# Running a per-batch LoRA product to its end before the heads' up and down products, in groups of eight units

**Profiler page.** One profiled execution on the slowest core, in us unless ns is written; L12 is line 12 of the kernel. 1 busy time (PEld: TensorE's weight loads), 2 busy tenths in 40 slices (PEclk: granted clock), 3 DMA queues, 4 the chain that ended last, 5 costly groups with the idle time before them and its releaser, 6 DMA issues.

```text
span 295.2 us, 4358 instructions
## 1 busy us (share of the span) xinstructions
PE 289.7 (98%) x1694; PEld 215.7 (73%) x1694; DVE 180.7 (61%) x211; ACT 159.9 (54%) x179; POOL 96.7 (33%) x92
## 2 busy tenths in 40 slices
PE   8999999999999999999999999999999999999994
PEld 7788888888898838887488865888468985444441
DVE  3599778689778455973659636686446623343333
ACT  5555454367764368344584265822853207777750
POOL 3000000048752027630627006702473405222234
PEclk9999999999999999999999999999999999999999
DMA  6999999999998947799476983876752854421335
GB/s 200 344 362 409 420 402 422 417 339 352 378 375 280 405 168 269 247 366 405 138 244 200 357 303 118 312 237 200 251 190 79 293 181 125 122 71 71 144 142 213
DMA packets 23699, 77.87 MB, mean 264 GB/s; under 512 B 2688, under 2 KB 11264, under 8 KB 18816
## 3 DMA queue, kind: packets, MB, share of 16 engines
q1 hardware_dynamic: 7056, 43.39, 39.0%
q0 software_dynamic: 7488, 25.18, 25.0%
q10 hardware_dynamic: 9136, 9.05, 8.9%
HBM read 60.82 MB, written 16.78 MB: 263 GB/s over the span
## 4 chain that ended last, share of the span: by engine, by line
PE 94%; DMA 2%; SPq 1%; POOL 1%; issue 1%; DVE 0%; ACT 0%; POOLq 0%; DVEq 0%
PE ps L637 38%; PE ps L643 19%; PE ps L696 19%; PE ps L672 6%; PE ps L675 5%; PE ps L678 5%; DMA w_raw<-w 2%; PE ps L606 1%; SPq L251 1%; POOL out_late L319 1%; PE ps L611 1%; SPq L223 1%; DVE w_raw L528 0%; ACT w_hi L429 0%; SPq L257 0%
## 5 line engine op out<-in xcount | busy, mean ns | idle before, releaser
L637 PE MATMUL ps<-x_pair,w_hi 128*128 128x512 f32 x480 | 115.1, 392 | 0.0
L637 PEld LDWEIGHTS ps<-x_pair,w_hi 128*128 128x128 f32 x480 | 88.1, 188 | 19.0 <-issue 1.8
L381 ACT ACTIVATE w_hi<-w_raw 128x1024 fp32r<-128x1024 f32 x58 | 58.4, 1058 | 61.9 <-PE ps L643 44.1
L415 ACT ACTIVATE hidden<-ps 128x1024 f32<-128x1024 f32 x64 | 61.6, 1029 | 54.9 <-PE ps L678 46.5
L490 DVE TENSOR_TENSOR w_lo<-w_raw,w_hi 128x1024 fp32r<-128x1024 f32 x60 | 71.0, 1221 | 11.7 <-ACT w_hi L381 11.0
L292 POOL DMA_INDIRECT t_raw<-y_rows,idx x32 | 33.7, 1054 | 114.6 <-DMA y_rows<-y_out 81.7
L643 PEld LDWEIGHTS ps<-x_pair,w_lo 128*128 128x128 f32 x480 | 61.5, 191 | 2.3
L643 PE MATMUL ps<-x_pair,w_lo 128*128 128x256 f32 x480 | 62.2, 283 | 0.0
L696 PE MATMUL ps<-hidden,down_sb 128*64 128x512 f32 (+1 forms) x264 | 57.4, 583 | 0.0
L518 DVE TENSOR_REDUCE y_out<-ps 128x256 f32<-128x512 f32 x64 | 42.9, 687 | 21.9 <-PE ps L643 20.0
L510 DVE TENSOR_TENSOR t_lo<-t_raw,t_hi 128x512 fp32r<-128x512 f32 x32 | 21.7, 695 | 47.8 <-ACT t_hi L405 42.5
(11 more groups left out here) (29 smaller groups left out, 119.6 us busy)
## 6 DMA issues: line engine op xcount, KB each, us to landing
w_raw<-w SPq DMA_DIRECT2D x29, 1024.0 KB
y_rows<-y_out ACTq DMA_DIRECT2D x32, 256.0 KB
x_raw<-x_cols SPq DMA_DIRECT2D x7, 1024.0 KB
w_raw<-w SPq DMA_DIRECT2D x4, 256.0 KB, 4.7
w_raw<-w SPq DMA_DIRECT2D x2, 512.0 KB, 8.1
hidden<-up SPq DMA_DIRECT2D x1, 1024.0 KB, 12.8
down_sb<-down SPq DMA_DIRECT2D x1, 1024.0 KB, 13.5
w_raw<-w SPq DMA_DIRECT2D x2, 384.0 KB, 7.0
```

Source lines behind the costliest of these rows:

```text
L381: nc.scalar.activation(w_hi[:, g % WS, k, :], w_raw[:, g % WRAW, k, :], ACT.Copy).then_inc(w_hi_done, 1)
L415: nc.scalar.activation(hidden[:, f % HS, m, :, :], up_banks(f, m)[:, :, :], ACT.Gelu).then_inc(gelu_done, 1)
L637: nc.tensor.matmul(y_bank(g, o), w_hi[:, ws, k, col], x_pair[:, xs, k, :, :], start=(k == 0), stop=False)
```

**Starting point.**

| | before |
|---|---|
| median of 3 runs | 296.39 us (296.34 to 296.70) |
| profiled execution: time / span | 297.15 us / 295.2 us |
| granted clock of TensorE | 0.998 |
| PE busy | 289.7 us (98%), 1694 matmuls |
| DVE busy | 180.7 us (61%) |
| ACT busy | 159.9 us (54%) |
| POOL busy | 96.7 us (33%) |
| moved by DMA | 77.87 MB |

**Task.**

```python
# x: [8, 256, 1024] f32; weight: [16, 1024, 1024]; up: [16, 64, 256]; down: [16, 256, 64]
w = weight[itok_B_0_15]                       # one adapter per batch element
y = einsum('bsi,boi->bso', x, w)              # the first product
t = y.reshape(2048, 1024)[:, perm].reshape(2048, 16, 64)
t = einsum('bhd,hdm->bhm', t, up)
t = gelu(t, approximate=False)
t = einsum('bhm,hmd->bhd', t, down)
out = x + t.reshape(2048, 1024)[:, argsort(perm)].reshape(8, 256, 1024)
```

**Modification.** TensorE runs all 32 units of the first product, then four groups of eight up units and eight down units. Up unit parts go round the four double banks; of the 16 parts of a group ACT takes 12 from PSUM with gelu, and DVE copies four (2, 5, 8, 11) to hidden, where ACT applies gelu in place later. hidden grows to eight units (HS = 8) and lies in the memory of x_pair, w_hi and w_lo, which are done by then. t_raw has 16 places instead of 6, t_lo is written over t_raw, and t_hi has 8 places. Splitting of the first eight t blocks happens beside the last 16 units of the first product. GpSimd gathers 8 blocks of t, 10 of x rows and 8 more of t during the first product. The output of the late half is one tensor with the early half, written by one scatter per unit.

```diff
-YS, TG, SS, HS, XR = 4, 6, 2, 4, 9
+YS, TG, SS, HS, XR = 4, 16, 8, 8, 10
+PAIR, BANKS = 2, 4
+GROUP = 8
+COPIED = (2, 5, 8, 11)
...
+        with ExitStack() as before_split:
+            t_raw = before_split.enter_context(nc.sbuf_tensor("t_raw", [P, TG, TOK], F32))
+        t_lo = sb("t_lo", [P, TG, TOK], F32R)
...
+        with ExitStack() as first_product:
+            x_pair = first_product.enter_context(nc.sbuf_tensor("x_pair", [P, XS, KT, 2, S], F32R))
+            w_hi = first_product.enter_context(nc.sbuf_tensor("w_hi", [P, WS, KT, OU], F32R))
+            w_lo = first_product.enter_context(nc.sbuf_tensor("w_lo", [P, WS, KT, OU], F32R))
         hidden = sb("hidden", [P, HS, MT, 2, TOK], F32)
...
# GpSimd
+            for f in range(FU):
+                gather_t(f)
+            for f in range(XR):
+                gather_rows(f)
+            for f in range(FU, TG):
+                gather_t(f)
+            for b in range(FU):
+                gather_late_rows(b)
+            for j in range(GROUPS):
+                for f in range(TG + GROUP * j, TG + GROUP * (j + 1)):
                     if f < NF:
                         gather_t(f)
+                for f in range(GROUP * j, GROUP * (j + 1)):
+                    scatter(f)
+                if j == 0:
+                    for f in range(XR, LATE):
                         gather_rows(f)
...
# ScalarE
+            for j in range(GROUPS):
+                gelu(j, 0)
+                if j == 0:
+                    y_park(NL - 1)
+                gelu(j, 1)
+                gelu(j, 3)
...
+                gelu(j, 12)
+                gelu_in_place(j, 2)
+                gelu(j, 13)
+                gelu_in_place(j, 5)
+                gelu(j, 14)
+                gelu(j, 15)
+                gelu_in_place(j, 8)
+                gelu_in_place(j, 11)
+                if j + 1 < GROUPS:
+                    for f in range(GROUP * (j + 1), GROUP * (j + 2)):
+                        t_high(f)
...
# VectorE
+            def up_copy(j, h):
+                dve.wait_ge(up_done, PARTS * j + h + 1)
+                nc.vector.tensor_copy(hidden[:, h // MT, h % MT, :, :], up_banks(h)[:, :, :]).then_inc(up_copied, 1)
...
+            for j in range(GROUPS):
+                for h in COPIED:
+                    up_copy(j, h)
...
# TensorE
+                    h = MT * (f % GROUP) + m
+                    if h >= BANKS:
+                        up_banks_free(j, h - BANKS)
+                    elif j == 0:
+                        pe.wait_ge(y_summed, OT * (NL - BANKS + h + 1))
+                    else:
+                        pe.wait_ge(added, GROUP * (j - 1) + 2 * (h + 1))
+                    acc = up_banks(h)
...
+            for g in range(PAIR, NL):
+                lora_unit(g)
+            for j in range(GROUPS):
+                for f in range(GROUP * j, GROUP * (j + 1)):
                     up_unit(f)
-                for f in units(p - 1):
+                for f in range(GROUP * j, GROUP * (j + 1)):
                     down_unit(f)
```

More of the change, by code:

```diff
@@ L42 @@
 HALF_PIECE = 2
-LAST_PAIR = 1
 APART = 1
@@ L54, with build @@
 WRAW, WS, XS = 4, 2, 2
-YS, TG, SS, HS, XR = 4, 6, 2, 4, 9
[L60 to L65, removed]
+YS, TG, SS, HS, XR = 4, 16, 8, 8, 10
+PAIR, BANKS = 2, 4
+GROUP = 8
+GROUPS = NF // GROUP
+PARTS = GROUP * MT
+COPIED = (2, 5, 8, 11)
+GELU_PLACE = {0: 0, 1: 1, 3: 2, 4: 3, 6: 4, 7: 5, 9: 6, 10: 7, 12: 8, 2: 9, 13: 10, 5: 11, 14: 12, 15: 13, 8: 14, 11: 15}
+UP_UNITS = (16, 17)
 UP_HEADS = FU // len(UP_UNITS)
-UP_AFTER, DOWN_AFTER = 7, 9
+UP_AFTER, DOWN_AFTER = 12, 15
+UP_AT = 8
+T_FROM = 16
 LATE = NF // 2
-LATE_BLOCKS = {3: (0, 1), 4: (2, 3, 4, 5, 6, 7)}
-SPLIT_BLOCKS = (FU - 2, FU - 1)
-def build(nc, x_cols, x_rows, x_late, w, up, down, perm, ids, out_rows, out_late):
+def build(nc, x_cols, x_rows, x_late, w, up, down, perm, ids, out_rows):
     y_rows = nc.dram_tensor("y_rows", [CH * D, TOK], F32, kind="Internal").ap()
@@ L107, in build @@
         y_out = sb("y_out", [P, YS, OT, S], F32)
-        t_raw = sb("t_raw", [P, TG, TOK], F32)
         t_hi = sb("t_hi", [P, SS, TOK], F32R)
-        t_lo = sb("t_lo", [P, SS, TOK], F32R)
+        rows = sb("rows", [P, XR, TOK], F32)
+        with ExitStack() as before_split:
[5 more added lines that the diff above has]
+            w_lo = first_product.enter_context(nc.sbuf_tensor("w_lo", [P, WS, KT, OU], F32R))
         hidden = sb("hidden", [P, HS, MT, 2, TOK], F32)
-        rows = sb("rows", [P, XR, TOK], F32)
+        x_hi, x_lo = x_pair[:, :, :, 0, :], x_pair[:, :, :, 1, :]
         ones = rows[:, 0, 0:P]
         late_rows = w_raw.rearrange("p w k o -> p (w k o)").rearrange("p (f t) -> p f t", t=2 * TOK)
-        up_raw = hidden[:, 0, :, :, :].rearrange("p m h t -> p (m h t)").rearrange("p (f m) -> p f m", f=FU)
-        ps = [pb(f"ps{i}", [P, 2, TOK]) for i in range(4)]
+        up_raw = t_raw[:, UP_AT:UP_AT + FU * M // TOK, :].rearrange("p s t -> p (s t)").rearrange("p (f m) -> p f m", f=FU)
+        ps = [pb(f"ps{i}", [P, 2, TOK]) for i in range(BANKS)]
         perm_in = sem("perm_in")
@@ L164, in build @@
         up_done = sem("up_done")
+        up_copied = sem("up_copied")
         gelu_done = sem("gelu_done")
@@ L175, in row_place, with up_banks, gelus_to, copies_to @@
             return late_rows[:, f % FU, late_half(f)] if f >= LATE else rows[:, f % XR, :]
[L177 to L200, removed]
-        def y_bank(g, o):
-            q = g // QUAD
-            return ps[2 * ((q + g % QUAD // 2 + (q == LEAD)) % 2) + g % 2][:, o, :].rearrange("p (c s) -> p c s", c=2)
+        def y_bank(g, o):
+            return ps[g % BANKS][:, o, :].rearrange("p (c s) -> p c s", c=2)
+        def up_banks(h):
+            return ps[h % BANKS]
+        def gelus_to(j, h):
+            return PARTS * j + GELU_PLACE[h] + 1
+        def copies_to(j, h):
+            return len(COPIED) * j + COPIED.index(h) + 1
         def token_parts(f):
@@ L212, in down_place @@
             if n == 1:
-                return ps[LAST_PAIR][:, 0, 0:S]
-            return down_bank(f)[:, token_parts(f)[0]]
+                return ps[0][:, 0, 0:S]
+            return ps[f % GROUP // 2][:, f % 2, :][:, token_parts(f)[0]]
         def w_landed(g):
@@ L276, in _ @@
                 nc.gpsimd.tensor_scalar(idx[:, chunk, :], idx[:, 0, :], D * chunk, None, ALU.add).then_inc(idx_ready, 1)
-            for half in range(2):
-                nc.gpsimd.tensor_scalar(idx_late[:, half, :], idx[:, 0, :], 2, half, ALU.mult, ALU.add).then_inc(idx_ready, 1)
-            pool.wait_ge(idx_ready, CH - 1 + 2)
+            pool.wait_ge(idx_ready, CH - 1)
             def rows_of(f):
@@ L289, in gather_t @@
                         pool.wait_ge(y_parked[s], 16 * (LU // YS) * (chunk + 1))
+                if f == UP_AT:
+                    pool.wait_ge(up_lo_done, len(UP_UNITS))
                 if f >= TG:
-                    pool.wait_ge(t_lo_done, f - TG + 1)
+                    pool.wait_ge(up_done, MT * (f - TG + 1))
                 nc.gpsimd.indirect_dma_start(t_raw[:, f % TG, :], None, y_rows[0:D * (chunk + 1), :],
@@ L306, in gather_late_rows @@
                 pool.wait_ge(w_lo_done, 2 * (g - PAIR + 1))
[L307 removed]
+                block_rows = bass.IndirectOffsetOnAxis(ap=idx[:, 0, b:b + 1], axis=0)
+                nc.gpsimd.indirect_dma_start(late_rows[:, b, :], None, x_late, block_rows).then_inc(late_rows_in[b], 16)
             def scatter(f):
                 pool.wait_ge(added, f + 1)
[L311 removed]
@@ L313, in scatter_late @@
[L313 to L323, removed]
@@ L325, in gather_t_pair @@
-            def gather_t_pair(p):
-                for f in units(p):
+                written = out_written[f % XR] if f < LATE else late_out_written
+                nc.gpsimd.indirect_dma_start(out_rows, rows_of(f), row_place(f), None).then_inc(written, 16)
+            for f in range(FU):
[6 more added lines that the diff above has]
+                gather_late_rows(b)
@@ L327, in gather_t_pair @@
+            for j in range(GROUPS):
+                for f in range(TG + GROUP * j, TG + GROUP * (j + 1)):
                     if f < NF:
                         gather_t(f)
[L330 to L353, removed]
-                        gather_rows(f)
-                for b in LATE_BLOCKS.get(k, ()):
-                    gather_late_rows(b)
@@ L357, in _ @@
-            for p in range(2 * BLOCKS + 2, PAIRS + 4):
-                gather_t_pair(p)
-                scatter_pair(p - 4)
+                for f in range(GROUP * j, GROUP * (j + 1)):
+                    scatter(f)
+                if j == 0:
+                    for f in range(XR, LATE):
+                        gather_rows(f)
             for s in range(XR):
                 pool.wait_ge(out_written[s], 16 * ((LATE - 1 - s) // XR + 1))
-            pool.wait_ge(late_out_written, 16 * (FU + len(SPLIT_BLOCKS)))
+            pool.wait_ge(late_out_written, 16 * (NF - LATE))
```

(210 more changed lines are left out.)

9 lines of the change are left out of this document (1 added, 8 removed).

**Predicted.** TensorE, busy 98% of the span, was taken as the bound; 12 x 0.22 + 5 x 0.24 = 3.8 us off, near 3.7 after two roughly offsetting terms of about 1 us, gave 292.8 us, range 290.8 to 296.6.

**Effect.** New time over old: 0.9819, so faster.

| | before | after |
|---|---|---|
| median | 296.39 us (296.30 to 297.04, 5 runs) | 291.19 us (290.82 to 291.35, 5 runs) |
| ratio after / before | | 0.9819 (95%: 0.9806 to 0.9832) |
| span of the profiled execution | 295.2 us | 289.1 us |

What follows compares the result with a forecast made beforehand.

Steps and rivals of the forecast that it cites:

- TensorE bounds both kernels: Whole kernel: TensorE is busy 98% of the span; no matmul goes away, only the cost of changing matmul kinds can shrink.
- A price per up turn of 0.22 us: Up product on TensorE: a turn of two units takes 2.96 us instead of 2.74; 12 fewer turns save 0.22 us each.
- A price per re-entry of the first product: First product after an up turn: four units take 22.48 us instead of 22.24; 5 re-entries saved at 0.24 us each.
- Nothing for the down turns: Down product on TensorE: the predicted sum had terms for up turns and re-entries only, none for down turns.
- About 1 us lost to handovers of banks: Runs of 16 up parts over four banks: handovers can eat PE's slack, 0.1 to 0.4 us per group, about 1 us.
- About 1 us of weight loads' waits: Last 50 us of the kernel before: weight loads' waits for DVE, about 1 us, should go.
- The danger of late weights under a burst of gathers: First product, 32 units beside 18 gathers in one burst: w late by 6 us in all would give 298.5 us; slower 0.15.

**Why the prediction was nearly right, and what it left out.**

The forecast was 292.8 us with faster as the likeliest outcome; 291.19 us was measured, inside the range of 290.8 to 296.6, near its lower end. The main cause of the gain is that TensorE changes the shape of its tiles less often: TensorE's list falls from 33 turns to 9, and of the 5.2 us about 4.9 are prices of changes that no longer occur. The other 0.3 us are what up turns near the end of the kernel before took beyond that.

- **TensorE bounds both kernels, so what can shrink is the cost of changing from one kind of matmul to another.** Right, as long as the PSUM banks are freed in time (see the handovers below). The matmuls are the same 1694 records, busy 98% of the span in both, and the sums of the turns differ by 5.15 us.
- **A price per up turn of 0.22 us, times 12 fewer turns.** Right. Turns of two units (2.945 us) and of eight (11.10 us) give 0.23 us per turn, 2.75 us in all. That it is a cost of TensorE itself was shown by putting a single pair of 64-row matmuls at 24 places of the first product: the kernel took 307.37 us, 16.2 more than the kernel after, where the pairs' streaming is 5.4, and its timeline shows 0.43 us for the two changes of each visit. One full-array matmul in the same places cost 5.6 us in all, just its streaming. With three pairs at each place the price stayed one per visit (317.46 us). And a full-array matmul of plain f32 cost its streaming alone (311.97 us): the change of tile shape costs, the change of number type doesn't. The Trainium skill, TensorEngine Tiling (Array Packing), Tiling Modes, Key Properties, says that changing the tiling mode drains TensorE. The runs agree that a change of mode has a price, 0.15 to 0.23 us for one change here; that it is a drain no run shows.
- **A price per re-entry of the first product (each time it goes on behind an up turn) of 0.24 us, times 5.** Right in kind; it is 0.21 us by the sum of the stretches (168.16 against 167.09 us). The 0.24 came from a unit read as 5.56 us, where the timeline over all units gives 5.57.
- **Nothing for the down turns.** This is the term that the sum left out. Up, down and first product are three shapes, and the sum priced the ways into two of them. Down turns of two, four and eight units (3.59, 7.01, 13.88 us) carry 0.15 us each; seven fewer turns (4 instead of 11) are the 1.06 us by which the down product got shorter. Making the groups four units long instead of eight, which is four more turns of each kind, cost 1.5 us (292.73 us), of which the timelines put 0.93 us on up turns and 0.59 on down turns.
- **About 1 us lost to handovers of banks in the runs of 16 parts.** Wrong: nothing was lost, all four up turns take 11.10 us, which is 48 steps at 0.2265 us and one price. But the worry named what the change hangs on. With ACT alone taking the parts out of PSUM the kernel took 299.04 us, slower than before, since ACT gets a gelu done only every 0.92 us and a part is computed in 0.68; with two copies by DVE per group 295.59 us, with four 291.34 us beside it. The 16 copies, four per group, are worth 7.9 us, more than the whole gain. The Trainium skill, TensorEngine Tiling (Array Packing), Performance Considerations, PSUM Bottleneck, advises ScalarE and VectorE together for emptying PSUM; the runs agree, with these numbers.
- **About 1 us of weight loads' waits in the last 50 us of the kernel before.** Mis-sized: what the up turns took beyond their price is 3.02 - 12 x 0.23 = 0.3 us, 0.19 of it in one turn (3.13 us instead of 2.945). The idle time of the weight loads was read as TensorE's. The forecast set this 1 us against the 1 us of handovers; both were too large, and that the errors nearly cancel is luck.
- **The danger of late weights under a burst of gathers.** It didn't come. The windows of the kernel after (columns: stretch, length, busy time and instructions of PE, PEld, DVE, ACT, POOL; granted clock, DMA share, GB/s):

```profile
60.00:85.00 25.00, 25.00 (x149) 22.26 (x148) 18.49 (x19) 9.85 (x9) 16.65 (x13) 1.00 0.99 387
85.00:105.00 20.00, 20.00 (x112) 17.47 (x111) 16.04 (x16) 10.80 (x10) 6.83 (x6) 1.00 1.02 412
```

  The DMA engines are full, and yet ACT, which splits the weights first, waited for them hardly at all, as its waits from 20 to 185 us show (us in total, times, longest us):

```profile
ACT w_hi L327 <- PE ps L583: 45.9, 20, 3.6
...
ACT w_hi L327 <- DMA w_raw<-w: 0.4, 1, 0.4
```

  A full share says that there is work queued, not that someone waits for it.

With the terms as measured the sum is 2.75 (up) + 1.07 (re-entries) + 1.06 (down) + 0.3 (late up turns of before) = 5.2 us, against the 3.7 us that the forecast took off. The spans of the profiled executions differ by 6.1 us, 0.9 of it in the opening. That part differs between executions: in the two profiled ones of the kernel after the first product ended at 185.18 and at 185.38 us, and at 186.07 us with groups of four, whose first product is the same. The profiled execution of the kernel before took 297.15 us, 0.8 above its median, and that of the kernel after 290.92, 0.3 below its own.

**What to carry to other kernels.**

When TensorE is full and its list of matmuls can't shrink, count the changes between tile shapes and price every one of them: the time of two turns of different length gives both the pace and the price. Longer turns pay only if the banks are emptied as fast as TensorE fills them, so work out the pace of the engine that empties them for the whole run, and split that work between two engines where it is slower. Before sizing a matmul from a turn, check how many records one matmul of the program leaves in the trace.

**What the runs showed of the hardware.**

- A change between full-array, 64-row and 64-column matmuls costs TensorE 0.15 to 0.23 us, with all operands ready; a visit of 64-row matmuls in the first product costs 0.41 to 0.43 us for both changes, one of 64-column matmuls 0.35 us (6.79 us for a unit and its visitor, less 5.57 and 0.87). At the start of an up turn the first weight load starts with its matmul, where the others run 0.23 us ahead. A change between the two number types at one shape costs nothing that can be measured (20.8 us for 24 f32 matmuls, 0.87 us each).
- A plain f32 matmul is two records in the trace. A pair of 64-column f32 matmuls over 512 columns of x streams for 0.87 us, the same as a single one over the full array.
- Long and short matmuls in turn (512 and 256 columns) take 0.3535 us per couple, in runs of 16 and 16 they take 0.3478.
- ACT gets a gelu of 128x1024 from PSUM done every 0.92 us in a run, though one takes 1.02 us (mean in the kernel after): neighbours overlap by 0.1 us. The Trainium skill, ScalarE: Activation LUTs, What ACT_TABLE_LOAD costs, gives an overlap of about 93 ns; the trace of the kernel after agrees.
